# Laying x out channel-first in memory and normalising it on GpSimd, with TensorE's transposes of x left out

### What is the reference?

```python
x = x + xattn(layernorm(x), ctx_512, Wq, w_kc_q, w_kc_kv, W_qr, W_kr, Wo)
x = x + moe(layernorm(x), router_w, w1, w2, w3)

def layernorm(x, eps=1e-05):
    m = jnp.mean(x, axis=-1, keepdims=True)
    v = jnp.var(x, axis=-1, keepdims=True)
    return (x - m) / jnp.sqrt(v + eps)

# xattn, per head
q_big = rope((h @ Wq.T) @ w_kc_q)
k_r, q_r = rope(kv_c) @ W_kr, q_big @ W_qr
out = softmax(q_r @ k_r.T) @ rope(kv_c) @ w_kc_kv.T @ Wo.T
```

### Which lines change?

The host passes x a second time with channels outermost in each group (x_turned). From the second group on, rows of x are loaded only for their statistics; scale and shift of each row go through memory and come back broadcast to all partitions; GpSimd multiplies and adds them to the channel-first x, ScalarE takes the hi part and GpSimd the rest, two buffers in turn. The first group is still transposed, loaded in four pieces, with two of its four batches normalised by ScalarE. Small operations of VectorE and GpSimd stand elsewhere in the slots, the sums of rotated halves are split in two calls, and the cast of the experts' weights is issued in eight parts.

```diff
-        xt_hi, xt_lo = sb("xt_hi", [P, KT, GB, S], fp32r), sb("xt_lo", [P, KT, GB, S], fp32r)
+        xt_hi, xt_lo = sb("xt_hi", [P, 2, KT, GB, S], fp32r), sb("xt_lo", [P, 2, KT, GB, S], fp32r)
...
+            def load_turned(g):
...
+                sp.dma_start(x_t, x_turned[g]).then_inc(x_t_loaded, 16)
+            def store_scales(g):
+                sp.wait_ge(shift_ready, g + 1)
+                sp.dma_start(scale_rows[g].rearrange("(s n) -> s n", s=S), scales[:].rearrange("p t b -> p (t b)")).then_inc(scales_stored, 16)
+            def load_scales(g):
+                at_least(sp, scales_taken, g - 1)
+                sp.wait_ge(scales_stored, 16 * g)
+                sp.dma_start(scales_wide[:].rearrange("p s n -> p (s n)"),
+                             scale_rows[g].unsqueeze(0).broadcast_to([P, S * 2 * GB])).then_inc(scales_loaded, 16)
...
+            def scale_x(g, k):
...
+                nc.gpsimd.tensor_tensor(x_t[:, k], x_t[:, k], scales_t[:, 0], ALU.mult).then_inc(x_scaled, 1)
+            def shift_x(g, k):
...
+                nc.gpsimd.tensor_tensor(x_t[:, k], x_t[:, k], scales_t[:, 1], ALU.add).then_inc(x_normed, 1)
+            def rest_of_x(g, k):
...
+                nc.gpsimd.tensor_tensor(xt_lo[:, g % 2, k], x_t[:, k], xt_hi[:, g % 2, k].bitcast(fp32),
+                                        ALU.subtract).then_inc(x_rest_done, 1)
...
                 if t.runs(1):
-                    add_turned(t.n - 1, 1, 2)
+                    add_turned_whole(t.n - 1, 1, 2)
+                if t.p == 6 and t.has_next_group():
+                    shift_x(t.g + 1, 0)
+                    shift_x(t.g + 1, 1)
+                    scale_x(t.g + 1, 2)
+                if t.p == 7 and t.has_next_group():
+                    rest_of_x(t.g + 1, 0)
+                    rest_of_x(t.g + 1, 1)
+                if t.runs(1):
+                    add_turned_halves(t.n - 1, 1, 2)
...
                 if t.runs(0):
-                    add_turned(t.n, 0, t.p % 2)
+                    add_turned_whole(t.n, 0, t.p % 2)
+                if t.p == 7 and t.has_next_group():
+                    rest_of_x(t.g + 1, 2)
+                    rest_of_x(t.g + 1, 3)
+                if t.runs(0):
+                    add_turned_halves(t.n, 0, t.p % 2)
...
+                if t.p == 3 and t.has_next_group():
                     deviations(t.g + 1)
+                    rotate_context(t.g + 1)
                 if t.p == 5 and t.has_next_group():
-                    rotate_context(t.g + 1)
-                if t.n == 10:
-                    cast_experts()
+                    scale_x(t.g + 1, 0)
+                    scale_x(t.g + 1, 1)
+                if t.p == 6 and t.has_next_group():
+                    scale_x(t.g + 1, 3)
+                    shift_x(t.g + 1, 2)
+                    shift_x(t.g + 1, 3)
+                if t.g == 1:
+                    cast_expert(t.p)
...
+            def take_x(g, k):
...
+                nc.scalar.activation(xt_hi[:, g % 2, k], x_t[:, k], ACT.Copy).then_inc(xt_hi_done, 1)
...
+            def behind_probs(t):
+                if t.p == 3 and t.has_next_group():
+                    group_moments(t.g + 1)
+                if t.routes(4, 2) is not None:
+                    choose(t.routes(4, 2))
+                    compare(t.routes(4, 2))
                 if t.routes(5, 2) is not None:
                     break_ties(t.routes(5, 2))
...
                     rank_experts(t.routes(5, 2))
...
+                if t.routes(6, 2) is not None:
+                    shares(t.routes(6, 2))
+                    weights(t.routes(6, 2))
...
                 out_product(t, 2)
-                if t.takes_rows():
...
-                    x_transposes(t.g + 1, 0, ps_rows)
...
-                if t.takes_rows():
...
-                    x_transposes(t.g + 1, 1, ps_rows)
                 keys(t)
...
+        "x_turned_dram": a["x"].reshape(GROUPS, GB, S, KT, P).transpose(0, 4, 3, 1, 2),
```

More of the change, by code:

```diff
@@ L67, in units_before, with layer_block @@
 def units_before(n):
-    return sum(many for slot, many in AHEAD.items() if slot < n) + E * max(0, n - SLOTS)
-def layer_block(nc, x, ctx_rows, wq, kcq, qr, kr, kc_kv, wo, rope_q, rope_kv, ident_in, router_in, strip_sum_in, w13, w2, before_in,
-                wq_split, kcq_split, v_split, attended, w13_b, w2_b, turned_rows, weight_rows, out):
+    return E * max(0, n - SLOTS)
+def layer_block(nc, x, x_turned, ctx_rows, wq, kcq, qr, kr, kc_kv, wo, rope_q, rope_kv, ident_in, router_in, strip_sum_in, w13, w2, before_in,
+                wq_split, kcq_split, v_split, attended, w13_b, w2_b, turned_rows, weight_rows, scale_rows, out):
     stack = ExitStack()
@@ L103, in layer_block @@
         v_ring = sb("v_ring", [P, 2, 2, 2, D], fp32r)
-        kc_kv_raw, wo_raw = sb("kc_kv_raw", [P, 2, DC]), sb("wo_raw", [P, 2, D])
+        kc_kv_raw = sb("kc_kv_raw", [P, 2, DC])
         tab_q = sb("tab_q", [P, 6, S])
@@ L128, in layer_block @@
         halves, mean, spread, var_eps = sb("halves", [P, GB, 2]), sb("mean", [P, GB, 1]), sb("spread", [P, GB, 1]), sb("var_eps", [P, GB, 1])
-        rstd = sb("rstd", [P, GB])
+        scales = sb("scales", [P, 2, GB])
+        rstd, shift = scales[:, 0], scales[:, 1]
+        x_rows = sb("x_rows", [P, 2, D])
+        scales_wide, scales_t = sb("scales_wide", [P, S, 2 * GB]), sb("scales_t", [P, 2, GB, S])
         minus_half = sb("minus_half", [P, GB])
-        shift = sb("shift", [P, GB])
         neg_max, row_sum, inv_sum = sb("neg_max", [P, 2, GB]), sb("row_sum", [P, 2, GB]), sb("inv_sum", [P, 2, GB])
         y = sb("y", [P, GB, D])
+        y_cast_at = here()
         y_cast = sb("y_cast", [P, KT, GB, S], bf16)
+        wo_raw = sb_at("wo_raw", [P, 2, D], fp32, y_cast_at)
         router, strip_sum, before = sb("router", [P, KT, STRIP]), sb("strip_sum", [P, E]), sb("before", [P, E, E])
@@ L173, in layer_block @@
         consts_loaded, x_loaded, kv_loaded = sem("consts_loaded"), sem("x_loaded"), sem("kv_loaded")
+        first_x_loaded = [sem(f"first_x_loaded{b}") for b in range(GB)]
         qr_loaded, kr_loaded, v_raw_loaded = sem("qr_loaded"), sem("kr_loaded"), sem("v_raw_loaded")
@@ L196, in layer_block @@
         out_done, acc_added = sem("out_done"), sem("acc_added")
-        shift_ready = sem("shift_ready")
+        shift_ready, xn_shifted = sem("shift_ready"), sem("xn_shifted")
+        x_t_loaded, scales_stored, scales_loaded, scales_taken, x_scaled, x_normed, x_rest_done = (
+            sem("x_t_loaded"), sem("scales_stored"), sem("scales_loaded"), sem("scales_taken"), sem("x_scaled"), sem("x_normed"),
+            sem("x_rest_done"))
         moe_loaded, experts_cast = sem("moe_loaded"), sem("experts_cast")
@@ L253, in units @@
                 return range(min(units_before(self.n), E * GROUPS), min(units_before(self.n + 1), E * GROUPS))
-            def takes_rows(self):
-                return self.p == PAIRS - 1 and self.has_next_group()
         def over_slots(eng, slot):
@@ L346, in refill_acc, with load_x_rows @@
                 load_acc(t.g, half)
+            def load_x_rows(g, half):
+                sp.wait_ge(stats_done, GB * g + 2 * half)
+                rows = slice(2 * half, 2 * half + 2)
+                sp.dma_start(x_rows[:], x_groups[g][:, rows]).then_inc(x_loaded, 16)
+            def load_turned(g):
+                if g == 1:
+                    sp.wait_ge(xt_done, GB)
+                else:
+                    sp.wait_ge(x_rest_done, KT * (g - 1))
+                sp.dma_start(x_t, x_turned[g]).then_inc(x_t_loaded, 16)
[7 more added lines that the diff above has]
+                             scale_rows[g].unsqueeze(0).broadcast_to([P, S * 2 * GB])).then_inc(scales_loaded, 16)
             def load_y(g):
@@ L386, in slot @@
                     sp.wait_ge(q_done, 2 * STEPS)
-                    sp.wait_ge(experts_cast, 32)
+                    sp.wait_ge(experts_cast, 32 * E)
                     sp.dma_start(w13_e[:], w13_b).then_inc(w13_e_loaded, 16)
@@ L414, in slot @@
                     store_rows(t.routes(3, 2))
-                if t.routes(7, 2) is not None:
-                    store_weights(t.routes(7, 2))
+                if t.routes(0, 3) is not None:
+                    store_weights(t.routes(0, 3))
                 if t.drains():
                     return
+                if t.p in (0, 2) and t.has_next_group():
+                    load_x_rows(t.g + 1, t.p // 2)
+                if t.p == 5 and t.has_next_group():
+                    load_scales(t.g + 1)
                 if t.splits(0):
@@ L433, in slot @@
                 if t.p == 1 and t.has_next_group():
-                    sp.wait_ge(xt_done, GB * (t.g + 1))
-                    sp.dma_start(xn[:], x_groups[t.g + 1]).then_inc(x_loaded, 16)
+                    load_turned(t.g + 1)
                     sp.wait_ge(kv_roped, t.g + 1)
@@ L447, in slot @@
                 load_kcq(t, 1)
```

(183 more changed lines are left out.)

69 lines of the change are left out of this document (2 added, 67 removed).

### What does the profiler show before the change?

How to read it: one execution, slowest core, us unless ns; L and a number is a source line. 1 busy time by engine, 2 the same in 40 slices (tenths; PEclk the granted TensorE clock), 3 DMA queues, 4 the chain that set the end, 5 groups by cost and what they waited for, 6 DMA issues and landing times.

```text
span 3384.4 us, 47435 instructions
## 1 busy us (share of the span) xinstructions
PE 3305.5 (98%) x17360; PEld 2398.3 (71%) x17392; DVE 2654.9 (78%) x4515; ACT 1283.0 (38%) x3631; POOL 1563.4 (46%) x1305
## 2 busy tenths in 40 slices
PE   6999999999999999999999999999999999999999
PEld 4667777777777777777777777777777777764444
DVE  5677879797888889797978888887979888865343
ACT  3333343434343434434343434343343434342322
POOL 5443545454444445454544444453544454435444
PEclk9999999999999999999999999999999999999999
DMA  6456453544535353544444453535354443537664
GB/s 213 144 171 217 134 173 133 166 151 134 176 131 175 126 189 118 179 139 163 144 149 156 147 169 121 189 122 184 127 171 139 161 150 127 170 142 273 223 228 169
DMA packets 171013, 549.30 MB, mean 162 GB/s; under 512 B 15552, under 2 KB 28736, under 8 KB 151872
## 3 DMA queue, kind: packets, MB, share of 16 engines
q1 hardware_dynamic: 170656, 543.13, 47.3%
q0 software_dynamic: 128, 3.15, 0.5%
HBM read 484.09 MB, written 68.42 MB: 163 GB/s over the span
## 4 chain that ended last, share of the span: by engine, by line
PE 86%; DVE 9%; DMA 2%; POOL 1%; issue 1%; ACT 0%; SPq 0%; POOLq 0%
PE ps_q L1122 9%; PE ps_out L1044 7%; PE ps_q L1044 7%; PE ps_q L1045 7%; PE ps_q L1046 7%; PE ps_out L1046 6%; PE ps_out L1045 6%; PE ps_big L1253 5%; PE ps_big L1044 4%; PE ps_big L1045 4%; PE ps_big L1046 4%; PE ps_s L1139 4%; PE ps_s L1146 3%; PE ps_s L1267 2%; PE ps_s L1044 2%; PE ps_q L1253 2%
## 5 line engine op out<-in xcount | busy, mean ns | idle before, releaser
L531 POOL TENSOR_TENSOR rot<-rot,turned 128x512 f32<-128x512 f32 x768 | 985.9, 1298 | 1477.5 <-DVE turned L949 1209.0
L913 DVE TENSOR_TENSOR acc<-ps_out,acc 128x512 f32<-128x512 f32 x512 | 353.4, 690 | 147.1 <-PE ps_out L1046 130.3
L657 ACT ACTIVATE q_hi<-ps_q 128x512 fp32r<-128x512 f32 x256 | 153.1, 598 | 779.0 <-PE ps_q L1046 779.0
L1044 PE MATMUL ps_out<-v_ring,ctx_hi 128*128 128x512 f32 x1024 | 413.7, 404 | 27.9 <-DVE acc L913 26.4
L662 ACT ACTIVATE probs<-ps_s,neg_max 128x128 f32<-128x128 f32 x1024 | 361.8, 371 | 193.7 <-DVE neg_max L917 193.7
L1044 PE MATMUL ps_q<-xt_hi,wq_ring 128*128 128x512 f32 x1024 | 399.7, 390 | 5.8 <-DVE q_lo L892 3.5
L1046 PE MATMUL ps_out<-v_ring,ctx_lo 128*128 128x512 f32 x1024 | 400.7, 391 | 0.0
L1045 PE MATMUL ps_out<-v_ring,ctx_hi 128*128 128x512 f32 x1024 | 400.1, 391 | 0.0
L1045 PE MATMUL ps_q<-xt_lo,wq_ring 128*128 128x512 f32 x1024 | 398.9, 390 | 0.0
L1046 PE MATMUL ps_q<-xt_hi,wq_ring 128*128 128x512 f32 x1024 | 398.7, 389 | 0.0
L892 DVE TENSOR_TENSOR q_lo<-ps_q,q_hi 128x512 fp32r<-128x512 f32 x256 | 176.1, 688 | 241.9 <-ACT q_hi L657 241.9
(11 more groups left out here) (139 smaller groups left out, 6527.8 us busy)
## 6 DMA issues: line engine op xcount, KB each, us to landing
wq_ring<-wq_split SPq DMA_DIRECT2D x240, 512.0 KB, 3.3
v_ring<-v_split SPq DMA_DIRECT2D x120, 1024.0 KB, 4.8
kcq_ring<-kcq_split SPq DMA_DIRECT2D x240, 384.0 KB, 3.0
wide<-weight_rows SPq DMA_DIRECT2D x16, 2048.0 KB, 9.2
xn<-x_dram SPq DMA_DIRECT2D x16, 1024.0 KB, 6.4
acc<-x_dram SPq DMA_DIRECT2D x32, 512.0 KB, 3.9
attended<-acc SPq DMA_DIRECT2D x32, 512.0 KB, 5.1
y<-attended SPq DMA_DIRECT2D x16, 1024.0 KB, 6.3
```

Source lines behind the costliest of these rows:

```text
L531: nc.gpsimd.tensor_tensor(rot[:, at, j], rot[:, at, j], turned[:, j], ALU.add).then_inc(rot_sum, 1)
L657: nc.scalar.activation(q_hi[:, side], ps_q[:], ACT.Copy).then_inc(q_hi_done, 1)
L913: nc.vector.tensor_tensor(acc[:, b], ps_out[:], acc[:, b], ALU.add).then_inc(acc_added, 1)
L1044: nc.tensor.matmul(out, w_hi, x_hi, start=i == 0, stop=False)
```

### How long did it take before?

| what | value |
|---|---|
| time, median of three | 3389.77 us |
| the profiled execution's own time | 3386.78 us |
| its span | 3384.4 us |
| TensorE busy (matmul) | 3305.5 us, 98% |
| VectorE, GpSimd, ScalarE busy | 2654.9, 1563.4, 1283.0 us |
| chain that ended last, share of TensorE | 86% |
| TensorE waits for VectorE's accumulation (acc) | 26.4 us in 20 waits |
| TensorE waits for GpSimd's probabilities | 13.0 us in 10 waits |
| first transpose, first projection start at | 12.43 us, 17.79 us |

### What did the forecast say?

The prediction took TensorE to bound the kernel where the change acts. From 3389.8 us it took 27 for transposes, 2 for the start and 5 for accumulation waits, giving 3356 us, 8 times in 10 between 3338 and 3376.

### Faster or slower?

Change in run time: -1.6%.

The changed kernel took 3335.05 us (median of five runs, 3324.84 to 3337.85) beside 3389.01 us for the kernel before (3386.78 to 3390.6): a ratio of 0.9837, 95% interval 0.9823 to 0.9852, so 54 us less. The prediction had 34 us less.

What follows compares the result with a forecast made beforehand.

Steps and rivals of the forecast that it cites:

- TensorE bounds the kernel, so its work comes off the end: TensorE, busy 594.93 of 600 us in the steady stretch, sets the time, so work taken off its queue shortens the kernel.
- A batch of four transposes costs 0.44 us, so 26 to 28 us in all: Around a group's last slot, removing four batches of x's transposes saves 1.8 us a group, over 15 groups.
- GpSimd's twelve new operations a group cost nothing: In slots 5 to 7, 12 operations of about 1.3 us each fit GpSimd's waits between sums, so nothing was counted.
- About 2 us off the start: Loading the first x in four pieces, half normalised by ScalarE, shortens the 17.79 us before the first projection.
- 5 us of the 26.4 us in which TensorE waits for the accumulation: Moving VectorE's small routing operations to GpSimd's waits, and 2.8 us less subtraction a group, recovers 5 us of TensorE's waits.

### Why was the prediction right in direction and short in size?

The main cause of the outcome is that two things of about equal size left TensorE's time: its own transposes of x, and its waits for VectorE's accumulation of the output (acc). Of these waits 13 came from small VectorE operations that stood beside GpSimd's work, and one from the cast of the experts' weights in one piece. With these two alone changed (the cast in eight parts, GpSimd's rotation of the context two slots earlier) and x still transposed, the kernel took 3361.87 us beside 3389.98 us, 28.1 us less. From there to the changed kernel's 3335.05 us it is 26.8 us, and 240 idle transposes put back into the changed kernel cost 25.8 us.

- *TensorE bounds the kernel, so its work comes off the end.* Right. Between 300 and 2700 us TensorE is busy without a gap after the change.
- *A batch of four transposes costs 0.44 us, so 26 to 28 us in all.* Right. The price was read from the steps between starts, not from the modelled lengths; the idle transposes made a group 1.79 us longer, 0.45 us a batch.
- *GpSimd's twelve new operations a group cost nothing.* Right. They took 1.29 to 1.30 us each, 233 us in all, and TensorE did not wait for them in any group after the first.
- *About 2 us off the start.* Mis-sized: the first projection starts at 17.08 us in place of 17.79, 0.7 us. The last piece of x still lands late: the last statistics start at 6.43 us, where all four started from 6.32 us before, and VectorE's first normalised rows start at 10.28 us in place of 10.81.
- *5 us of the 26.4 us in which TensorE waits for the accumulation.* This is the step that failed: the term was mis-sized. All but 5.1 us of the wait went, and about 24 us came of it where 5 were forecast. The 26.4 us was taken as one sum, but its 20 waits are of three kinds: 13 of 1.24 us one group apart, one of 5.77 us, and six behind the last group, 4.5 us together. The change took away the first two kinds and left the third. The 13 come from VectorE's three weight operations, of which two stretch from about 0.2 us to 1.3 us and the third to 0.7 us while GpSimd adds and rotates the context; with the rotation moved away and nothing else, the kernel took 3372.45 us beside 3389.2 us, 16.8 us less. The one comes from the cast of 3.15 MB, beside which the accumulation's rows landed 17.4 us after their issue; in eight parts, alone, the kernel took 3381.56 us beside 3389.2 us, 7.6 us less. That is more than the wait of 5.77 us: TensorE's clock was also 0.64 for 4.5 us behind it.

For the 13 waits the prediction named the right move (VectorE's small operations go to where GpSimd waits), but worked out no price for it and put it into one allowance with the subtractions that leave VectorE. Those were not what helped: with the weight operations put back into slot 5 of the changed kernel, and the subtractions still gone, the wait was there again at 1.34 us a group and the time was 3348.35 us. The cast in eight parts had no term in the sum at all. With the measured sizes the sum is 27 + 0.7 + 24 = 52 us, beside 54 us measured; the rest is within the spread of the runs.

### What carries over to other kernels?

Ask of a total of waits when they fall before giving it a share of the gain: the 13 waits here that came once a group, at one place and of one length, had one cause and went together. Small VectorE operations with two SBUF operands belong where GpSimd is idle; beside it they took up to seven times their own length (1.33 us in place of 0.18), and the engine that waited in the end, TensorE, was neither of the two. In a full TensorE queue an operation's price is the step between starts (0.11 us a transpose here), not its modelled length (0.28 us).

### What did the runs show of the hardware that was not expected?

Runs of one kernel differ by more than 10 us, and the difference goes with the mean granted clock: the kernel after took 3324.84 us at a mean of 0.998 and 3337.85 us at 0.994. In the profiled executions the loss lies mostly in the first group, where TensorE waits often: between 30 and 300 us the clock was 0.96 before and 0.92 after, a mean of stretches at 0.50 (1.2 GHz) and at 1.00 (2.4 GHz). So the span of the profiled execution after holds a few microseconds of this, and the lengths of a group, all measured at a clock of 1.00, are the better measure of the change: 185.01 to 181.70 us.
